# Scalar edge attributes replicated by broadcasting loads instead of matmuls in a graph tensor-product kernel

### What does this kernel compute?

```python
h = jnp.maximum(_layernorm(x, axis=-1), 0.0)
# _L0_gnn_ref(h, edge_index, edge_attr_32, ...), edge_index = (src, dst)
def fctp_messages(x, e, W1, W2, W3, W4):
    xs, xv = _split(x, 64, 32)
    es, ev = _split(e, 8, 8)
    s1 = einsum('ea,eb,abc->ec', xs, es, W1) * (1.0 / sqrt(64 * 8))
    s2 = einsum('eai,ebi,abc->ec', xv, ev, W2) * (1.0 / (sqrt(3.0) * sqrt(32 * 8)))
    v1 = einsum('ea,ebi,abc->eci', xs, ev, W3) * (1.0 / sqrt(64 * 8))
    v2 = einsum('eai,eb,abc->eci', xv, es, W4) * (1.0 / sqrt(32 * 8))
    return concatenate([(s1 + s2) / sqrt(2), ((v1 + v2) / sqrt(2)).reshape(E, -1)], -1)
row, col = (edge_index[0], edge_index[1])
messages = fctp_messages(h[col], edge_attr, W1, W2, W3, W4) @ Wm + bm
agg = segment_sum(messages, row, num_segments=N_NODES)
upd = concatenate([h, agg], axis=-1) @ Wu + bu
out = x + (h + upd)
```

### What was edited?

The scalar attributes of a block are laid out ahead of the launch as four rows of 1024 values (`es_rows`), one row for each group of 32 partitions. SyncE loads each row, broadcast to its 32 partitions, into a new SBUF buffer `es_rep`, two deep: four loads of 128 KB for each block, after the block's other early loads. The ES step of `products` reads `es_rep` in place of a PSUM bank pair, so both of its inputs lie in SBUF. TensorE replicates for the three vector steps alone, and the two bank pairs alternate among these.

```diff
-REPS = {ES: (0, 1), EV0: (2, 3), EV1: (4, 5), EV2: (6, 7)}
+REPS = {EV0: (2, 3), EV1: (4, 5), EV2: (6, 7)}
...
+        es_rep = sb("es_rep", [P, 2, 2, W], F32)
...
-        def pair_of(u):
-
-            n = 2 * (u % 2)
+        def pair_of(u, q):
+
+            n = 2 * ((q + EV.index(u)) % 2)
             return ps[:, n:n + 2, :]
...
                 sp.dma_start(src_rep[:, q, :], srcf_dram[bass.ds(k, 1), :].to_broadcast([P, W])).then_inc(s_srl[q], 16)
 
+                for r in range(4):
+                    sp.dma_start(es_rep[V0 * r:V0 * (r + 1), q, :, :].rearrange("p j w -> p (j w)"),
+                                 es_rows[bass.ds(k * 4 + r, 1), :].to_broadcast([V0, 2 * W])).then_inc(s_esl[q], 16)
...
             def products(k, q, c, u):
-                dve.wait_ge(s_rep, k * STEPS + u + 1)
                 if u == ES:
+                    dve.wait_ge(s_esl[q], (c + 1) * (4 * 16))
...
-                banks = pair_of(u)
+                if u in EV:
+                    dve.wait_ge(s_rep, k * len(EV) + EV.index(u) + 1)
+                    banks = pair_of(u, q)
...
-                                           banks[:, :, None, :].to_broadcast(shape), ALU.mult)
+                                           es_rep[:, q, :, None, :].to_broadcast(shape), ALU.mult)
...
             def replicate(k, q, c, u):
-                if u == ES:
+                if u == EV0:
                     pe.wait_ge(s_etl[q], (c + 1) * 16)
-                if after(k, 1) or u >= 2:
-                    pe.wait_ge(s_prod, k * STEPS + u - 1)
-                banks = pair_of(u)
+                if after(k, 1) or u == EV2:
+                    pe.wait_ge(s_prod, {EV0: k * STEPS - 1, EV1: k * STEPS, EV2: k * STEPS + EV0 + 1}[u])
+                banks = pair_of(u, q)
...
                     scalars(k + 1)
-                    replicate(k + 1, o, c + q, ES)
 
             rows_to_columns(0, 0, 0, S_ROWS)
             rows_to_columns(0, 0, 0, V_ROWS)
             scalars(0)
-            replicate(0, 0, 0, ES)
...
+    es = padded(inputs["edge_attr_32"][:, 0:EB], 0).reshape(P, NB, G, 2, 4)
+    a["es_rows"] = es.transpose(1, 4, 3, 2, 0).reshape(NB * 4, 2 * W)
```

More of the change, by code:

```diff
@@ L103, in pass_over_nodes, with tp_message_passing @@
                 stage(At(NB // RING - 1, RING + u - lag))
-def tp_message_passing(nc, x, src, dst, src_rows, e, w1, w2, w3, w4, wm, bm, wu, bu, out):
+def tp_message_passing(nc, x, src, dst, src_rows, es_rows, e, w1, w2, w3, w4, wm, bm, wu, bu, out):
     ctx = ExitStack()
@@ L254, in tp_message_passing @@
         s_srl = [sem(f"src_row_loaded{q}") for q in range(2)]
+        s_esl = [sem(f"scalar_edge_rows_loaded{q}") for q in range(2)]
         s_count = sem("same_source_counted")
```

### What does the profiler show before the change?

How to read it: one execution, slowest core, us unless ns; L and a number is a source line. 1 busy time by engine, 2 the same in 40 slices (tenths; PEclk the granted TensorE clock), 3 DMA queues, 4 the chain that set the end, 5 groups by cost and what they waited for, 6 DMA issues and landing times.

```text
span 2086.2 us, 41217 instructions
## 1 busy us (share of the span) xinstructions
PE 1927.5 (92%) x11380; PEld 1041.6 (50%) x11380; DVE 1730.3 (83%) x3267; ACT 1262.7 (61%) x2553; POOL 1448.2 (69%) x1490
## 2 busy tenths in 40 slices
PE   6999999699999999999999999999999999999995
PEld 5888888344444444444444444444444444444442
DVE  8999999488888888888888888888888888888884
ACT  5777777455566666665555556666666556556662
POOL 4455555367777777777777777777777777777774
PEclk9999999799999999999999999999999999999998
DMA  5999998445545555555545555555555545554552
GB/s 182 360 337 312 313 313 297 134 103 108 107 104 105 108 106 107 108 108 107 104 104 110 107 105 105 106 108 106 109 107 108 105 104 106 110 106 104 105 105 34
DMA packets 198537, 290.80 MB, mean 139 GB/s; under 512 B 40627, under 2 KB 123071, under 8 KB 198509
## 3 DMA queue, kind: packets, MB, share of 16 engines
q1 hardware_dynamic: 123018, 226.11, 34.9%
q0 software_dynamic: 75264, 64.28, 21.8%
q10 hardware_dynamic: 226, 0.10, 0.0%
HBM read 107.08 MB, written 106.17 MB: 102 GB/s over the span
## 4 chain that ended last, share of the span: by engine, by line
PE 76%; ACT 16%; issue 5%; DMA 1%; POOL 1%; DVE 1%; ACTq 0%; SPq 0%; POOLq 0%; DVEq 0%
PE ps L930 9%; PE ps L945 9%; PE ps L933 9%; PE ps L941 9%; PE ps L914 6%; PE ps L958 6%; PE ps L959 5%; PE ps L904 5%; PE ps L961 5%; ACT dd_s L609 4%; PE ps L843 3%; ACT prod L527 3%; PE ps L892 3%; PE ps L964 3%; PE ps L962 2%
## 5 line engine op out<-in xcount | busy, mean ns | idle before, releaser
L461 POOL DMA_INDIRECT out_rows<-dd_s,row_slot x392 | 626.9, 1599 | 238.2 <-DMA out_rows<-dd_s,row_slot 128.8
L778 DVE TENSOR_TENSOR prod<-operand,ps 128x5120 f32<-128x5120 f32 x98 | 537.8, 5487 | 168.8 <-ACT operand L599 148.4
L451 POOL DMA_INDIRECT hg<-h_dram,dst_slot x392 | 389.1, 993 | 125.1 <-issue 115.0
L783 DVE TENSOR_TENSOR prod<-operand,ps 128x1024 f32<-128x1024 f32 x294 | 358.1, 1218 | 107.7 <-PE ps L914 105.2
L785 DVE TENSOR_TENSOR prod<-operand,ps 128x1024 f32<-128x1024 f32 x294 | 356.7, 1213 | 0.0
L480 POOL TENSOR_TENSOR prod<-prod 128x512 f32<-128x512 f32 x196 | 246.0, 1283 | 86.1 <-DVE prod L785 85.9
L617 ACT ACTIVATE tp<-ps 128x512 f32<-128x512 f32 x196 | 106.4, 594 | 317.9 <-PE ps L945 317.9
L593 ACT ACTIVATE operand<-ht_raw 32x512 f32<-32x512 f32 x392 | 245.8, 627 | 5.9
L914 PE MATMUL ps<-et,rep 96*128 96x512 bf16 x784 | 236.2, 382 | 3.8 <-DVE prod L778 3.8
L582 ACT ACTIVATE operand<-ps 32x512 f32<-32x512 f32 x392 | 229.8, 586 | 5.6 <-PE ps L896 2.3
L958 PE MATMUL ps<-wfa,tp 128*128 128x160 f32 x784 | 184.6, 317 | 15.2 <-ACT m_s L609 10.1
(11 more groups left out here) (110 smaller groups left out, 3047.4 us busy)
## 6 DMA issues: line engine op xcount, KB each, us to landing
operand<-ht_raw SPq DMA_DIRECT2D x1176, 64.0 KB
h_dram<-prod SPq DMA_DIRECT2D x49, 640.0 KB, 5.3
out_rows<-prod SPq DMA_DIRECT2D x49, 640.0 KB, 3.4
src_rep<-srcf_dram SPq DMA_DIRECT2D x98, 256.0 KB, 3.5
prod<-in_x SPq DMA_DIRECT2D x27, 640.0 KB, 6.7
prod<-in_x SPq DMA_DIRECT2D x22, 560.0 KB, 5.0
et_dram<-et_w SPq DMA_DIRECT2D x49, 192.0 KB, 5.4
et<-et_dram SPq DMA_DIRECT2D x98, 96.0 KB, 2.2
```

Source lines behind the costliest of these rows:

```text
L451: pool.indirect_dma_start(out=hg[:, q, t, :], out_offset=None, in_=h_dram, in_offset=bass.IndirectOffsetOnAxis(ap=dst_slot[:, q, t:t + 1], ...
L461: pool.indirect_dma_start(out=out, out_offset=bass.IndirectOffsetOnAxis(ap=row_slot[:, q, t:t + 1], axis=0), in_=dd_s[:, q, t, :], in_offs ...
L778: last = v.tensor_tensor(prod[:, q, f:f + 10, :].rearrange("p (j n) w -> p j n w", j=2), op[:, None, XS:XS + 5, :].to_broadcast(shape), ba ...
L783: v.tensor_tensor(prod[:, q, f:f + 2, :], op[:, XV + i3:XV + i3 + 1, :].to_broadcast([P, 2, W]), banks, ALU.mult)
```

### How fast was the old version?

| | |
|---|---|
| time, median of 3 runs | 2089.07 us (2088.9 to 2089.47) |
| the profiled execution: time, span | 2087.88 us, 2086.2 us |
| TensorE matmul (PE) busy | 1927.5 us, 92% |
| VectorE (DVE) busy | 1730.3 us, 83% |
| GpSimd (POOL) busy | 1448.2 us, 69% |
| ScalarE (ACT) busy | 1262.7 us, 61% |
| granted TensorE clock, mean | 0.99 of full speed |
| DMA: SyncE's queue | 226.11 MB, 34.9% of 16 engines' span |
| DMA: GpSimd's queue | 64.28 MB, 21.8% |
| chain that ended last | PE 76%, ACT 16%, issue 5%, DMA 1%, POOL 1%, DVE 1% |

### Faster or slower?

Slower: a run takes 19.6% more time than it did.

The changed kernel takes 2502.28 us (median of 4 runs, 2479.52 to 2516.15) beside 2089.27 us before: ratio 1.1965, 95% interval 1.187 to 1.206. It is slower by a fifth. The profiled execution spans 2493.5 us, 407.3 us more than the one before.

What follows compares the result with a forecast made beforehand. The prediction took TensorE to bound the edge loop: removing 0.53 us of replication in 98 blocks saves 52 us from 2089.27 us, forecasting 2037 us, between 2010 and 2072, with the upper end allowing for slower scatters.

Steps and rivals of the forecast that it cites:

- TensorE's replication out of its sequence: Edge loop, between last scalar matmul and vector contraction: removing the replication saves 0.53 us in each of 98 blocks, 52 us.
- the hold: Rival: the product, reading SBUF twice, holds GpSimd off for 5.49 us; 3.3 us a block stay, 2410 us; chance 0.1.
- One overlap: Evidence against the rival: a scatter issue overlapping VectorE's two-input work on src_rep and upto still takes 1.59 us, though briefly overlapped.
- GpSimd's two waits: In the rival: GpSimd's waits before additions (86.1 us) and for scatters (128.8 us) absorb 2.19 us a block.
- TensorE sets the pace: Edge loop: TensorE is busy in 9 tenths of every slice, and the chain of waits is 76% TensorE.
- the loads would land in time and cost little: SyncE queue: 512 KB more per block, asked for a block ahead, lands in time but shares DMA engines with the scatters.
- 0.35 us a block to spare: GpSimd's wait before its additions, 0.88 us a block, covers the 0.53 us saved, with 0.35 us left.

### Why was the prediction wrong?

**The main cause.** The scalar product multiplies two SBUF operands, and while it runs (5.5 us in each of 98 blocks) the gather issue, scatter issue or addition that GpSimd has reached does not get done. GpSimd was busy 457 us longer for the same instructions, and the program took 413 us longer. With nothing but that one operand moved from PSUM to SBUF, TensorE's replication and the order of work left as they were and the loads in place, the kernel took 2506.08 us; with the loads in place and the operand left in PSUM it took 2091.42 us. The difference, 415 us, is as large as the whole loss (2502.28 against 2089.27 us).

**The step that failed.** The forecast of 2037 us took TensorE's replication out of its sequence, 0.53 us in each of 98 blocks, and left GpSimd's issues and additions at their times. The prediction named the hold as a rival, priced it at 2410 us, and gave it a chance of 0.1, because a scatter issue that overlapped VectorE's other work with two SBUF inputs (the comparisons that fill `same`, mostly 0.35 to 0.48 us each) still took 1.59 us. One overlap was read, and it was one that could not decide. In the trace of the kernel before, 68 scatter issues start inside such a comparison. Of these, 53 do so in the last 0.12 us of one, where a hold is too short to be seen in the duration, and 6 in its first 0.09 us, where they kept their time. The overlap that was read lay at the seam of two comparisons, 0.04 us before the end of the one (1627.01) and 0.04 us into the next. The 9 others, which start 0.10 to 0.16 us into a comparison, took 1.79 to 1.85 us, every one of them. One of them in the timeline before the change:

```profile
644.80 0.48 DVE L798 SCALAR_TENSOR_TENSOR same<-src_rep,srcf_slot,upto 128x256 f32<-128x256 f32 x1
...
644.91 1.84 POOL L461 DMA_INDIRECT out_rows<-dd_s,row_slot  x1 [1.37 <-DMA out_rows<-dd_s,row_slot]
```

The scatter issue starts 0.11 us into the comparison and ends at 646.75, 1.47 us after the comparison ends (645.28): the same 1.47 us that scatter issues show behind the long product after the change. The spread of the issue's duration gave it away, too (tile view before: minimum, median and maximum in ns):

```profile
L461 POOL DMA_INDIRECT out_rows<-dd_s,row_slot x392: 1557/1596/1852, 433.6 to 2078.0; - x196
```

The longest issue, 0.26 us above the median, is one of these 9: held by an instruction of under half a microsecond. With the product of 5.49 us to wait for, the longest scatter issue of the changed kernel took 6.95 us. The sign of it was in the trace, in the tail and not in the mean. The Trainium skill, SBUF — State Buffer, Who interferes with whom, states that a VectorE instruction with two SBUF inputs contends with a GpSimd instruction that reads SBUF. These runs agree: in the changed kernel gather issues that start inside the product end 0.87 us after it, scatter issues 1.47 us.

**The size of the rival.** 2410 us was too little. The prediction took 5.49 us a block for the hold and let GpSimd's two waits, for the additions (86.1 us) and for the scatters' landing (128.8 us), absorb 2.19 of them, so that 3.3 us a block stayed, 323 us. The trace after has 457 us more of GpSimd's work, 4.66 us a block, and of the two waits only the first gave way: ahead of the additions it fell by 79 us, to 7.4, while the idle time ahead of scatter and gather issues rose by 27 us (238.2 to 261.7 and 125.1 to 129.0). 457 - 79 + 27 = 405 us, and the profiled execution is 407 us longer: with 7.4 us of waiting for the products left, GpSimd's own work and its scatters set the pace.

On TensorE the same loss runs through three terms. It waits for the additions 336.4 us, in 48 blocks of 98. After such a wait it works for a while at the lower of its two levels:

```profile
1224.10:1229.50 5.40, 5.34 (x14) 2.11 (x15) 0.03 (x1) 1.58 (x3) 4.33 (x5) 0.50 0.28 44
1199.30:1202.10 2.80, 2.80 (x17) 1.07 (x14) 2.80 (x1) 0.67 (x2) 2.80 (x1) 1.00 0.95 227
```

These are two stretches of the changed kernel, from the same contraction to the same message matmul, behind a wait and without one (length, busy time of TensorE, its weight loads, VectorE, ScalarE and GpSimd, granted clock, DMA share, GB/s): a granted clock of 0.50, that is 1.2 of 2.4 GHz, and 5.40 us for the work of 2.80. So 2.6 us more here. Over all 48 stretches behind a wait the median is 5.36 us, beside 2.80 without one, and the excess adds up to 109 us. Less the 52 us that TensorE no longer spends on the replication, 336 + 109 - 52 = 393 us of the 407; the other 14 us were not traced. The prediction had no term for the clock.

**What held.** TensorE sets the pace, and the replication stood in its sequence for 0.53 us a block: the changed kernel's blocks without a wait last 16.4 us, where blocks lasted 16.92 on average. With the rows copied to PSUM by ScalarE, so that the product has one SBUF operand, the replication gone and the loads there, the kernel took 2052.35 us; 37 of the forecast 52 us came back. That the loads would land in time and cost little held as well: added alone, they cost 1.7 us. That GpSimd would have 0.35 us a block to spare afterwards did not quite: with the copy by ScalarE its wait before the additions fell to 21.3 us in all, 0.22 us a block, and TensorE began to wait for it, 6.6 us in all.

### What carries over to other kernels?

Before an operand of a long VectorE instruction is moved from PSUM to SBUF, look at what GpSimd does at that time, issues of indirect DMA included: here one issue or addition was caught per product, a scatter issue for as much as 5.4 us. To see from a trace whether two engines hold each other off, look at the longest durations and at the end of the one against the end of the other; a mean, or one overlap, does not show a hold by short instructions. And price a new wait of TensorE with the clock that follows it: here waits of 7.0 us on average cost another 2.3 us each.

### What did the runs show of the hardware that was not expected?

- An indirect DMA issue on GpSimd that starts inside a plain VectorE multiplication of two fp32 SBUF operands is held until its end (84 of 89 issues in the changed kernel). Issues already under way when the product began kept their time: 26 gather and 26 scatter issues, at 0.99 and 1.59 us.
- The hold works the other way, too: with nothing but the product's operand moved to SBUF, products that met additions of GpSimd took up to 9.14 us instead of 5.49.
- Held once per block, GpSimd did not settle into an even, slower pace: blocks of 16.4 us and of 24.5 to 27.7 us alternate in the changed kernel. Why it is every second one stays open.
